# Tile 0 first in the tail, late key scales first, and 46 unread products on TensorE

**Profiler page.** How to read it: one execution, slowest core, us unless ns; L and a number is a source line. 1 busy time by engine, 2 the same in 40 slices (tenths; PEclk the granted TensorE clock), 3 DMA queues, 4 the chain that set the end, 5 groups by cost and what they waited for, 6 DMA issues and landing times. The chain is left out here.

```text
span 376.8 us, 6254 instructions; the slowest of 8 cores (367.4 to 376.8 us)
## 1 busy us (share of the span) xinstructions
PE 320.0 (85%) x2236; PEld 219.8 (58%) x2236; DVE 288.6 (77%) x541; ACT 219.5 (58%) x348; POOL 182.8 (49%) x242
## 2 busy tenths in 40 slices
PE   0499999799999989999999785898886788897875
PEld 0356777577777767877777342156654556563332
DVE  0879987276657579699899757999995899968582
ACT  1664536535665653545565212469997699964751
POOL 2564784344664243756556000267776677633200
PEclk9999999989999999999999969589999899999969
DMA  6999503035543372252358844149379993100001
GB/s 124 341 304 303 188 0 114 5 106 181 177 129 118 130 244 71 70 173 79 78 208 312 257 190 173 55 143 292 126 239 247 335 275 140 57 2 0 1 2 56
DMA packets 19507, 56.94 MB, mean 151 GB/s; under 512 B 2578, under 2 KB 3346, under 8 KB 18452
## 3 DMA queue, kind: packets, MB, share of 16 engines
q1 hardware_dynamic: 19184, 56.01, 47.0%
q10 hardware_dynamic: 292, 0.53, 0.6%
HBM read 55.88 MB, written 0.66 MB: 150 GB/s over the span
## 5 line engine op out<-in xcount | busy, mean ns | idle before, releaser
L1444 DVE CUSTOM_DVE_ANT_0 d_scores<-d_ps,key_scales_bcast 128x1024 f32<-128x1024 f32 x64 | 75.8, 1218 | 7.3 <-DMA key_scales_bcast<-s_sk_late 4.4
L345 POOL TENSOR_TENSOR f_ffn_low<-f_ffn,f_w_high 128x512 fp32r<-128x512 f32 x32 | 48.7, 1521 | 66.2 <-ACT f_w_high L515 66.2
L1381 ACT ACTIVATE d_steps<-d_scores,d_bias,query_scales 128x2048 uint16<-128x2048 f32 x32 | 67.2, 2100 | 5.1 <-POOL d_bias L1334 5.1
L1596 PE MATMUL d_ps<-key_stepsT,query_stepsT 128*128 128x512 bf16 x128 | 43.2, 426 | 11.8 <-DVE d_max L1444 9.1
L1616 PE MATMUL d_pp<-identb,d_steps 128*128 128x128 bf16 x512 | 36.5, 224 | 6.3 <-DVE d_stepsT L1468 6.3
L1616 PEld LDWEIGHTS d_pp<-identb,d_steps 128*128 128x128 bf16 x512 | 30.6, 100 | 9.6 <-DVE d_stepsT L1468 7.7
L345 POOL TENSOR_TENSOR f_ctx_split_v<-ctxT,f_ctx_split_v 128x512 fp32r<-128x512 f32 x16 | 22.5, 1406 | 19.6 <-ACT f_ctx_split_v L515 19.5
L1333 POOL TENSOR_SCALAR d_minus_largest<-d_max,d_minus_sq 128x1 f32<-128x1 f32 x32 | 11.9, 373 | 40.5 <-DVE d_max L1444 39.5
L1626 PEld LDWEIGHTS d_po<-value_steps,d_stepsT 128*128 128x128 f16 x512 | 20.7, 97 | 15.1 <-DVE d_stepsT L1468 3.4
L1374 ACT COPY d_stepsT<-d_pp 128x512 uint32<-128x512 uint32 x36 | 20.3, 585 | 15.2 <-PE d_pp L1616 15.2
L655 ACT ACTIVATE f_gelu<-f_ph,f_bias 128x256 f32<-128x256 f32 x16 | 7.6, 474 | 33.9 <-PE f_ph L1027 33.9
(11 more groups left out here) (283 smaller groups left out, 816.9 us busy)
## 6 DMA issues: line engine op xcount, KB each, us to landing
key_scales_bcast<-s_sk_early SPq DMA_DIRECT2D x16, 768.0 KB, 7.4
f_ffn<-in_ffn SPq DMA_DIRECT2D x16, 640.0 KB, 5.4
values_and_weights<-in_w1T SPq DMA_DIRECT2D x8, 512.0 KB, 6.4
values_and_weights<-in_w2T SPq DMA_DIRECT2D x8, 512.0 KB, 6.9
weight_blocks<-in_w2T SPq DMA_DIRECT2D x4, 1024.0 KB, 12.2
key_scales_bcast<-s_sk_late SPq DMA_DIRECT2D x16, 256.0 KB, 8.1
ctxT<-in_ctxT SPq DMA_DIRECT2D x3, 1024.0 KB, 13.7
ctxT<-in_w1T SPq DMA_DIRECT2D x2, 1024.0 KB, 6.5
```

Of the source, the lines that this page charges most:

```text
L345: return eng.tensor_tensor(out.bitcast(F32R), x, y, ALU.subtract)
L1381: act.activation(PI[:, j, :], S[:, j, :], ACT.Exp, bias=nb[:, w, j:j + 1], scale=c["sq"][:, w % QT, HG * (w // QT) + j:HG * (w // QT) + j ...
L1444: dve.tensor_tensor_reduce(S[:, j, h * HALF:(h + 1) * HALF], PS[:, u % 2, :], SK[:, SLOT_OF[head % RING], h * HALF:(h + 1) * HALF], 1.0, - ...
L1596: last = pe.matmul(PS[:, h, q * 512:(q + 1) * 512], Q[:, w % QT, w // QT, j, :], K[:, w // QT, at:at + 512], start=True, stop=True)
```

**Starting point.**

| what | value |
|---|---|
| median of three runs | 377.22 us |
| profiled execution: its own time, span of its slowest core | 378.6 us, 376.8 us (core 5) |
| spans of the eight cores | 367.4 to 376.8 us |
| mean granted TensorE clock of the cores | 0.945 to 0.967 |
| busy share PE, DVE, ACT, POOL | 85%, 77%, 58%, 49% |
| attention begins on core 5 (first matmul of the scores) | 234.85 us |
| PE idle before it transposes the rounded hidden steps of tile 0 | 2.85 us |

**Task.**

```python
x = x + _L0_xattn_ref(_layernorm(x), ctx_2048)      # fp8-quantised product with the context
x = x + _L0_ffn_ref(_layernorm(x), ...)             # 8 experts' adapters, top 2, gelu, F = 2048
x = x + _L1_xattn_ref(_layernorm(x), ctx_2048, ...) # attention, 16 heads of 32, 2048 keys
x = x + _L1_ffn_ref(_layernorm(x), ...)             # ternary weights, relu squared, F = 2048
```

```python
h = _bitlinear(x, w1, g1)
h = jnp.square(jax.nn.relu(h))
return _bitlinear(h, w2, g2)
```

**Modification.** In the front part, the late key scales are stored and loaded before weight blocks 3 and 4 instead of after them. VectorE finds the scales of the last key tile before the experts' result and rounds the tile later, and it copies the query steps of a tile before it takes the next. TensorE transposes the late key scales first, splits the second query product around a transpose, and makes 8, 3, 12 and 8 products into a bank that nothing reads. In the last window of attention ScalarE copies units 4 to 7 instead of 7 alone. In the tail tile 0 is projected and normalised before the last window's output is scaled; TensorE transposes it inside the projection of tile 1, and makes 5, 2 and 14 more unread products.

```diff
+def keep_busy(pe, c, bank, n):
+    for _ in range(n):
+        pe.matmul(bank, c["identb"][:, :], c["v"][:, 0, :], start=True, stop=True)
 # SyncE, front
-                for n in range(1, 2 + WMS):
+                for n in range(1, 3):
                     load_weight_block(sp, c, a, n)
                 sp.wait_ge(*of_act("late_key_scales_copied"))
...
                     load_key_scales(sp, c, s, head, "sk_late")
+                for n in range(3, 2 + WMS):
+                    load_weight_block(sp, c, a, n)
 # ScalarE, front
                 k_copied(TT - 2)
-                for j in range(QT):
-                    act.wait_ge(z2p_s, j + 1)
-                    act.copy(ZQ[:, :, j * P:(j + 1) * P], blocks(PH[:, j, :], P)).then_inc(zq_s, 1)
                 act.wait_ge(*of_pe("late_key_scales_transposed"))
                 act.wait_ge(sk_out, 32)
                 act.copy(SKT[0:H * TL, 0, :], KTR[0:H * TL, 0:P]).then_inc(of_act_s, 1)
+                for j in range(QT):
+                    act.wait_ge(z2p_s, j + 1)
+                    act.copy(ZQ[:, :, j * P:(j + 1) * P], blocks(PH[:, j, :], P)).then_inc(zq_s, 1)
 # VectorE, front: head_steps is split into head_scales and head_rounded, k_steps into k_found and k_rounded
                 dve.tensor_tensor(TA[:, 0, :], TA[:, 0, :], TA[:, 1, :], ALU.add).then_inc(t2r_s, 1)
+                k_found(TT - 1)
                 for j in range(QT):
...
                 normalise(3 * QT - 1)
-                k_steps(TT - 1)
+                k_rounded(TT - 1)
...
                     dve.tensor_copy(KI[:, t, :], KR[:, :]).then_inc(qi_s, 1)
-                for t in range(QT):
                     dve.wait_ge(qtr_s, t + 1)
 # TensorE, front, after the expert product
+                pe.wait_ge(sk_s, 2)
+                turn(("s", 0))
+                pe.transpose(KTR[0:H * TL, 0:P], SKL[:, :, :].rearrange("p h t -> p (h t)"), c["ident"][:, :]).then_inc(of_pe_s, 1)
+                pe.wait_ge(vi_s, len(CHUNKS_OF_V))
+                keep_busy(pe, c, PT2[:, :], 8)
                 pe.wait_ge(z_s, 2 * QT + 1)
                 z_transpose(PH[:, 0, :], 0, z2p_s)
+                keep_busy(pe, c, PT2[:, :], 3)
                 q_product(0)
                 pe.wait_ge(z_s, 2 * QT + 2)
                 z_transpose(PH[:, 1, :], 1, z2p_s)
-                pe.wait_ge(sk_s, 2)
-                turn(("s", 0))
-                pe.transpose(KTR[0:H * TL, 0:P], SKL[:, :, :].rearrange("p h t -> p (h t)"), c["ident"][:, :]).then_inc(of_pe_s, 1)
-                q_product(1)
                 k_transpose(TT - 1)
-                for t in range(QT):
-                    pe.wait_ge(qi_s, t + 1)
-                    steps_transpose(KP[:, t, :], KI[:, t, :]).then_inc(qtr_s, 1)
+                q_product(1, range(KB - 1))
+                q_transpose(0)
+                q_product(1, range(KB - 1, KB))
+                keep_busy(pe, c, PT2[:, :], 12)
+                q_transpose(1)
+                keep_busy(pe, c, PT2[:, :], 8)
 # attention and tail
-    LAST_ON_ACT = (7,)
+    LAST_ON_ACT = (4, 5, 6, 7)
 # ScalarE: the copy of OT[:, 1, KB - 1, :] moves behind x_transposed(act, act.copy, 0)
 # VectorE, last window
-                for t in range(QT):
-                    dve.wait_ge(otp_s, t + 1)
-                    ot_copied(t, slice(0, KB - 1))
-                    copy_out(w, 2 + t)
-                copy_out(w, 4)
+                dve.wait_ge(otp_s, 1)
+                ot_copied(0, slice(0, KB - 1))
+                copy_out(w, 2)
+                copy_out(w, 3)
                 dve.wait_ge(otp_s, 3)
                 ot_copied(0, slice(KB - 1, KB))
-                copy_out(w, 5)
+                ot_copied(1, slice(0, KB - 1))
+                dve.wait_ge(c["gains_in"], 48)
+                projected(0)
+                normalise(0)
                 inverse_sums(w)
-                copy_out(w, 6)
-                projected(0)
                 output(w)
-
-                dve.wait_ge(c["gains_in"], 48)
-                normalise(0)
                 projected(1)
                 normalise(1)
 # TensorE, last window and tail; hidden(i) is split into x_transpose(i) and hidden(i)
-                project(0, range(2))
+                project(0, first)
+                pe.wait_ge(ot_s, 2)
+                project(0, range(KB - 1, KB))
                 pair(transposes, 2)
                 pair(products, 1)
-                pe.wait_ge(ot_s, 3)
-                project(0, range(2, KB))
                 pair(transposes, 3)
                 pair(products, 2)
+                pair(products, 3)
+                pe.wait_ge(ot_s, 3)
                 project(1, range(1))
-                pair(products, 3)
+                x_transpose(0)
                 project(1, range(1, KB - 1))
...
                 pe.wait_ge(wi_s, HG * NB)
-                for i in range(QT):
-                    hidden(i)
+                hidden(0)
+                keep_busy(pe, c, PTH[:, 0, :], 5)
+                x_transpose(1)
+                keep_busy(pe, c, PTH[:, 0, :], 2)
+                hidden(1)
+                keep_busy(pe, c, PTH[:, 0, :], 14)
```

More of the change, by code:

```diff
@@ L666, in _ @@
                 k_copied(TT - 2)
+                act.wait_ge(*of_pe("late_key_scales_transposed"))
+                act.wait_ge(sk_out, 32)
+                act.copy(SKT[0:H * TL, 0, :], KTR[0:H * TL, 0:P]).then_inc(of_act_s, 1)
                 for j in range(QT):
@@ L669, in _ @@
                     act.copy(ZQ[:, :, j * P:(j + 1) * P], blocks(PH[:, j, :], P)).then_inc(zq_s, 1)
-                act.wait_ge(*of_pe("late_key_scales_transposed"))
-                act.wait_ge(sk_out, 32)
-                act.copy(SKT[0:H * TL, 0, :], KTR[0:H * TL, 0:P]).then_inc(of_act_s, 1)
                 k_copied(TT - 1)
@@ L728, in v_rounded, with head_scales @@
                     dve.tensor_tensor(c["v"][:, t:t + n, :].bitcast(I16), v_raw(t, n), RVB.unsqueeze(1).to_broadcast([P, n, D]), ALU.mult).then_inc(vr_s, 1)
-                def head_steps(product, b, scales, scale, added, scales_ready=None):
-                    heads = blocks(QK[:, :], HD)
+                heads = blocks(QK[:, :], HD)
+                def head_scales(product, b, scales, scale, added, scales_ready=None):
                     dve.tensor_tensor(QK[:, :], product, b[:, :], ALU.add).then_inc(added[0], 1)
@@ L738, in head_steps, with head_rounded @@
                         dve.sem_inc(scales_ready, 1)
+                def head_rounded(scales, scale):
                     st.then(dve.reciprocal(rq[:, :], scales))
@@ L742, in head_steps, with k_found @@
                     st.then(dve.tensor_tensor(blocks(KR[:, :], HD), heads, bcast(rq[:, :], HD), ALU.mult))
-                def k_steps(t):
+                k_scales = lambda t: SKE[:, :, t] if t < TE else SKL[:, :, t - TE]
+                def k_found(t):
                     dve.wait_ge(pk_s, t + 1)
@@ L747, in k_steps, with k_rounded @@
                         dve.wait_ge(ki_s, t)
-                    head_steps(kp(("k", t)), BK, SKE[:, :, t] if t < TE else SKL[:, :, t - TE], 1.0, (kf_s, t + 1), sk_s if t in (TE - 1, TT - 1) else None)
+                    head_scales(kp(("k", t)), BK, k_scales(t), 1.0, (kf_s, t + 1), sk_s if t in (TE - 1, TT - 1) else None)
+                def k_rounded(t):
+                    head_rounded(k_scales(t), 1.0)
                     if t >= 2:
@@ L886, in _ @@
                     if f >= 1:
-                        k_steps(f - 1)
+                        k_found(f - 1)
+                        k_rounded(f - 1)
                     if f in MAXIMA_AT:
@@ L919, in _ @@
                         dve.wait_ge(qi_s, t)
-                    head_steps(ACC[:, t, :], BQ, c["sq"][:, t, :], float(HD) ** -0.5, (qf_s, t + 1))
+                    head_scales(ACC[:, t, :], BQ, c["sq"][:, t, :], float(HD) ** -0.5, (qf_s, t + 1))
+                    head_rounded(c["sq"][:, t, :], float(HD) ** -0.5)
                     dve.wait_ge(ktr_s, TT - 1 + t)
                     dve.tensor_copy(KI[:, t, :], KR[:, :]).then_inc(qi_s, 1)
-                for t in range(QT):
                     dve.wait_ge(qtr_s, t + 1)
@@ L1153, in _, with q_product, q_transpose @@
                     pe.matmul(ACC[:, j, :], TA[:, 0, j * P:(j + 1) * P], B2[:, :], start=False, stop=True).then_inc(ffn_s, 1)
-                def q_product(t):
+                def q_product(t, parts=range(KB)):
                     pe.wait_ge(zq_s, t + 1)
-                    for k in range(KB):
+                    for k in parts:
                         last = pe.matmul(ACC[:, t, :], ZQ[:, k, t * P:(t + 1) * P], WQ[:, k, :], start=(k == 0), stop=(k == KB - 1))
-                    last.then_inc(pq_s, 1)
+                        if k == KB - 1:
+                            last.then_inc(pq_s, 1)
+                def q_transpose(t):
+                    pe.wait_ge(qi_s, t + 1)
+                    steps_transpose(KP[:, t, :], KI[:, t, :]).then_inc(qtr_s, 1)
+                pe.wait_ge(sk_s, 2)
```

(9 more changed lines are left out.)

**Predicted.** Unhidden chains of small pieces between TensorE, VectorE and ScalarE, before attention and in the tail, with long products there starting at half clock, were taken to bound the time: 377.2 - 2 - 2 = 373.2 us, range 370.0 to 376.4.

**Effect.** New time over old: 0.9926, so faster.

The changed kernel takes 375.23 us (median of 20 runs, 371.71 to 377.52) against 377.43 us of the kernel before (20 runs): 2.2 us less, ratio 0.9926, 95% interval 0.9905 to 0.9946. In some executions the cores of one die get a lower clock and the kernel takes longer; the medians in us count every execution, the ratios only those without this.

A forecast was written before the change was run, and what follows sets the result against it.

The forecast's parts named there:

- 2 us on the stretch between loop and attention: Front part: 3.0 us from the query product, 0.4 us cost, 0.8 us taken back by copies; counted as 2 us net.
- 2 us on the tail: After attention: tile 0 first and faster products give 2 us, and 3 if VectorE's order helps more.
- The first query product: Between loop and attention: 6.67 us against 3.70 for the second; unread products ahead keep the faster rate, 3.0 us less.
- VectorE's new order: Front part: finding the last key scales earlier costs x some 0.4 us; earlier copies of query tile 0 take back 0.8.
- The late scales: Front part: late key scales leave before weight blocks 3 and 4, so they do not become the next wait; no size.
- Tile 0 first: Tail: tile 0's projection ends nearly 2 us sooner, its steps come some 4 us earlier, hidden(0) starts 1.5 us earlier.
- its factors come 3.0 us sooner: Tail: hidden(0)'s first half takes 1.8 instead of 3.4 us at the high clock; tile 0's hidden factors 3.0 us earlier.
- The 14 unread products behind hidden(1): Tail: 14 products (3 us at 0.22) overrun a wait now shorter, losing about 1.5 us of the 3.0 again.
- Output(0): Tail: took 6.40 us against 3.61 for output(1), at clock 0.56; tile 1's VectorE chain takes over after some 1 us.
- Output(1): Tail: now follows a real pause and may fall to the low clock, costing up to 2.8 us; transposes delayed 1 to 2 more.

**Why the prediction was right, and where its steps failed.**

The prediction was 373.2 us (370.0 to 376.4), faster by more than 0.5%. Measured are 375.23 us, 0.74% less than before: the direction and the range held, the gain was 2.2 us and not 4.0. That the range held is partly luck. The sum put 2 us on the stretch between loop and attention and 2 us on the tail; in the medians of the cores these gave 1.0 and 0.8 us, and 1.4 us came from the first windows of attention, which the sum did not contain.

The main cause of the gain is TensorE's granted clock between the loop and the second window of attention, which the unread products of the front part hold up. With those 31 products alone added to the old kernel, in its old orders, the ratio is 0.9927 (0.9890 to 0.9964); the whole change has 0.9926. With all new orders and none of the 52 products it is 0.9991 (0.9957 to 1.0025), no gain that can be told from none. Two stretches carry it. From the expert product to the first score maxima the products save 1.7 us in the old order (21.0 to 19.3 us). VectorE's first two windows of attention fall from 21.6 to 20.2 us, as it no longer waits for scores made at a clock of 0.50. The Trainium skill, "TensorE: Matmul & The Clock Gate", section "What's actually happening", says that a gate passes only part of TensorE's clock pulses by how busy the engine has been; the rows agree, with a clock of 0.50 at the start of attention behind waits of 2.82 and 1.63 us on core 5 before, and of 1.00 behind unread products on six of eight cores after.

Point by point:

- The first query product took 6.67 us before, and unread products ahead of it were to bring 3.0 us by keeping the faster rate: right mechanism, wrong size. I took the duration before from the slowest core of one run. Over the eight cores it was 5.1 to 6.7 us with a median of 5.4, and 3.70 us on all of them after; that is 1.7 us.
- VectorE's new order was to cost 0.4 us, since it finds the last key scales ahead of x, and to take back 0.8 us, as the copies of query tile 0 no longer stand at the end: here the second half failed. The cost is there: the addition to x starts 0.48 us later. The 0.8 us is not: without unread products the time from the last transposes of the queries to the scores fell from 2.03 to 1.89 us, as ScalarE's 1.16 us of copies of tile 1 end almost together with VectorE's. A cost was left out, too: the second query product, split around a transpose, takes 3.99 us instead of 3.70. These parts are read from the traces, no run took them apart; the sum is measured: with the unread products the stretch is 20.1 us in the new order and 19.3 us in the old. So the new front order costs 0.8 us.
- As written, 3.0 less 0.4 plus 0.8 makes 3.4 us, and the prediction counted 2 without saying what takes the rest (with the 0.8 read as a loss it would be 1.8; the rows bear out neither, since the copies changed some 0.1 us); in the tail its terms 3.0, less 1.5, plus 1 make 2.5, also counted as 2. These discounts, for which it gave no reason, brought it nearer to the measured time.
- What I did not see: the clock at which attention begins. The prediction ends the front part at the first scores. With the last 8 unread products of the front part left out, the first two windows took 21.8 us, with them 20.2 us; attention begins 0.2 us sooner without them, so they are worth 1.4 us, almost as much as the query product.
- The late scales were to leave first, so that they do not become the next wait: not on the path. With the weight blocks still ahead of them attention began at its earliest, 19.3 us, and the first two windows were as short. The waits for later key scales are the same before and after, 15.7 us for the fifth window.
- Tile 0 first was to make hidden(0), the first product of tile 0 in the last layer, start 1.5 us sooner: held, 16.1 against 17.5 us after attention's last maximum on core 6. That its factors come 3.0 us sooner was mis-sized. Half of the 3.0 us was hidden(0)'s low clock on the slowest core, 5.09 us; five of eight cores did not have it (3.63 us). On core 6, one of them, the hidden steps came 1.1 us sooner.
- The 14 unread products behind hidden(1) were to overrun a shorter wait by about 1.5 us: held. The first steps of tile 0 were ready at 355.75 us, the transposes began at 357.41. With 5 in place of 14 they began 1.5 us sooner on every core; the kernel took 373.96 us in 6 executions (ratio 0.9879, 0.9829 to 0.9929), an interval that overlaps that of the whole change.
- Output(0), the second product of tile 0, was to bring 1 us at the high clock: no gain of the products. With the new orders and no unread product, output(0) was at the high clock on all eight cores too. What the kernels with the new tail order share is a shorter wait ahead of it, at most 1.4 us before the transposes where the kernel before has 2.5 to 2.9. Without unread products the tail was 41.1 us, with them 42.2: in the tail they cost more than they give.
- Output(1) might fall to the low clock: it did, on two of eight cores (5.21 against 3.61 us), and on five of eight with 5 products in place of 14.

So the whole change is a gain of 1.7 + 1.4 us from the clock in front, less 0.8 us for the front order, plus 1.9 us of the tail order, less 1.1 us for the tail's products: 3.1 us in the medians of one profiled execution each. The tail's terms are the weaker ones: the same old tail took 43.0, 43.0 and 44.4 us in three kernels, and the new tail alone gave a ratio of 1.0000 (0.9969 to 1.0031). The time moved by 2.2 us. It is the slowest core's: of the two slowest after the change, one lost the clock in the first windows (21.5 us), the other in output(1). But most of the spread of 9 us between the cores comes from elsewhere: after the change the first query product starts between 213.9 and 219.1 us, and the fifth window, with its waits for key scales, takes 13.7 to 16.8 us. Why a core loses the clock where its neighbours do not was not tried, nor the old front order with the new tail and 5 products, which these figures recommend.

**What to carry to other kernels.**

Where a chain between engines leaves TensorE waiting and a long product follows, fill the wait with unread products up to the moment its operands are ready, and look at the wait ahead of the next phase too: here the 8 products ahead of attention, which cost 0.2 us, gave 1.6 us in its first two windows. Count them against the wait that is left after all other changes, as each one too many is on the path. Before moving one engine's work off the end of a chain, look for the other engine that ends beside it. And size a clock effect by all cores of the run, not by the slowest.

**What the runs showed of the hardware.**

- The granted clock differs between cores at the same place of the same program: the same eight matmuls took 5.1 to 6.7 us before, and hidden(0) 3.6 us on five cores and 5.0 to 5.3 us on the other three.
- The low clock stayed on a TensorE with much to do: on core 5 before, at 0.50 from 235 to 245 us, it was busy 8.2 of 10 us at half speed, and the low level had not ended. On core 7 after, at 1.00, it was busy 6.3 of the same 10 us and kept the high level.
- Short waits went with either level. On core 5 before, hidden(0) ran at the low level, 5.09 us, behind waits of 1.27 and 0.73 us with four transposes between them; on core 6, behind waits of 1.28 and 0.73 us, it took 3.63 us.
